# One PSUM bank moved from the layers of a chunk to the transposes, which then run three steps ahead

**Profile.** How to read it: one execution, slowest core, us unless ns; L and a number is a source line. 1 busy time by engine, 2 the same in 40 slices (tenths; PEclk the granted TensorE clock), 3 DMA queues, 4 the chain that set the end, 5 groups by cost and what they waited for, 6 DMA issues and landing times.

```text
span 2185.5 us, 33758 instructions
## 1 busy us (share of the span) xinstructions
PE 2121.7 (97%) x13556; PEld 1186.1 (54%) x13556; DVE 1162.7 (53%) x2412; ACT 480.1 (22%) x874; POOL 47.6 (2%) x114
## 2 busy tenths in 40 slices
PE   5899999999999999999999999999999999999998
PEld 4777888875444444544444444454454444444444
DVE  6887777764434433433553684475353353344356
ACT  7887777632101101200210110010000000000000
POOL 0000000000000000100000000000000000000000
PEclk9999999999999999999999999999999999999999
DMA  9999989893663564577256366547636745646693
GB/s 333 351 324 310 292 287 279 261 326 120 245 251 132 193 240 184 180 258 260 82 220 234 153 219 244 211 158 270 260 121 224 263 164 215 257 183 232 250 369 133
DMA packets 114169, 507.58 MB, mean 232 GB/s; under 512 B 12768, under 2 KB 18272, under 8 KB 70112
## 3 DMA queue, kind: packets, MB, share of 16 engines
q1 hardware_dynamic: 112096, 499.14, 63.5%
q0 software_dynamic: 1920, 6.29, 0.9%
HBM read 434.08 MB, written 71.30 MB: 231 GB/s over the span
## 4 chain that ended last, share of the span: by engine, by line
PE 86%; DVE 8%; ACT 3%; issue 2%; ACTq 0%; POOL 0%; DVEq 0%; POOLq 0%
PE bank L1008 26%; PE bank L1009 26%; PE bank L1010 26%; ACT ysum L563 2%; PE bank L1019 2%; DVE blocks L735 2%; DVE blocks L729 2%; PE bank L1089 2%; PE bank L1080 2%; PE bank L1104 2%; ACT blocks L595 1%; PE bank L1137 1%; DVE y_part L769 0%; DVE y_part L758 0%; PE bank L1135 0%
## 5 line engine op out<-in xcount | busy, mean ns | idle before, releaser
L1008 PE MATMUL bank<-blocks,x_parts 128*128 128x512 f16 (+1 forms) x3836 | 1181.3, 323 | 40.8 <-DVE blocks L735 40.5
L1009 PE MATMUL bank<-blocks,x_parts 128*128 128x512 f16 (+1 forms) x3836 | 1180.4, 322 | 0.0
L1010 PE MATMUL bank<-blocks,x_parts 128*128 128x512 f16 (+1 forms) x3836 | 1179.7, 322 | 0.0
L769 DVE SCALAR_TENSOR_TENSOR y_part<-bank,x_undo,y_part 128x512 f32<-128x512 f32 x545 | 408.4, 749 | 720.8 <-PE bank L1010 720.8
L1008 PEld LDWEIGHTS bank<-blocks,x_parts 128*128 128x128 f16 x3836 | 375.6, 98 | 350.9 <-DVE blocks L735 48.7
L1009 PEld LDWEIGHTS bank<-blocks,x_parts 128*128 128x128 f16 x3836 | 375.8, 98 | 297.3 <-issue 21.9
L1010 PEld LDWEIGHTS bank<-blocks,x_parts 128*128 128x128 f16 x3836 | 375.8, 98 | 292.1
L649 ACT ACTIVATE x_parts<-x_f,x_scale 128x512 f16<-128x512 f32 x80 | 57.7, 722 | 663.1 <-DVE x_scale L712 663.1
L735 DVE TENSOR_TENSOR blocks<-bank,blocks 128x512 f16<-128x512 f32 x256 | 171.9, 685 | 52.0 <-ACT blocks L595 51.4
L1019 PE MATMUL bank<-ident,blocks 128*128 128x128 f32 x1024 | 157.0, 277 | 14.3 <-DVE blocks L729 14.3
L595 ACT ACTIVATE blocks<-bank 128x512 f16<-128x512 f32 x256 | 150.6, 595 | 66.2 <-PE bank L1019 63.9
(11 more groups left out here) (86 smaller groups left out, 778.6 us busy)
## 6 DMA issues: line engine op xcount, KB each, us to landing
blocks<-adjT SPq DMA_DIRECT2D x343, 1024.0 KB, 4.8
blocks<-adj SPq DMA_DIRECT2D x128, 512.0 KB, 6.0
adjT<-blocks SPq DMA_DIRECT2D x256, 256.0 KB, 5.1
x_f<-x POOLq DMA_DIRECT2D x16, 256.0 KB, 5.2
x<-x_f POOLq DMA_DIRECT2D x8, 256.0 KB, 3.9
result<-x_f SPq DMA_DIRECT2D x8, 256.0 KB, 4.6
mat<-mats SPq DMA_DIRECT2D x1, 704.0 KB, 12.7
vec<-rowvecs SPq DMA_DIRECT2D x1, 256.0 KB, 5.5
```

What stands on the lines that cost most here:

```text
L769: nc.vector.scalar_tensor_tensor(y_part[:, i, :], src, x_undo[:, s % 2, c:c + 1], y_part[:, i, :], ALU.mult, ALU.add).then_inc(s_evict, 1)
L1008: nc.tensor.matmul(to, x_parts[:, s % 2, k, 0, :], head, start=start, stop=False)
L1009: nc.tensor.matmul(to, x_parts[:, s % 2, k, 0, :], tail, start=False, stop=False)
L1010: return nc.tensor.matmul(to, x_parts[:, s % 2, k, 1, :], head, start=False, stop=stop)
```

**Old kernel.**

- time, median of three runs: 2187.06 us
- profiled execution, its own time: 2187.28 us
- span of its trace: 2185.5 us
- TensorE matmuls: 2121.7 us busy, 97% of the span
- VectorE: 1162.7 us, 53%
- ScalarE: 480.1 us, 22%
- granted TensorE clock, mean: 0.999
- one tail (line 735): 0.685 us
- one head (line 595): 0.595 us

**Reference program.**

```python
def mlp(x, W1, b1, W2, b2, W3, b3):
    a = jax.nn.leaky_relu
    return a(a(a(x @ W1 + b1) @ W2 + b2) @ W3 + b3)

def L0(u):                       # v, u over three rounds
    for _ in range(3):
        v = mlp(adj @ u, *uv)
        u = mlp(adj @ v, *vu)
    return v
def L1(x):                       # A = a*adj + (1-a)*I, rows divided by their sum
    return relu((inv_degree[:, None] * A @ x) @ W.T + b)
def L2(x):
    return x @ W_self.T + (adj @ x) @ W_neigh.T + b
def L3(x):
    h = relu(adj @ (f1[:, None] * (adj @ (x @ W1))))
    return adj @ (f2[:, None] * (adj @ (h @ W2)))
x = layernorm(x + L0(x))
x = layernorm(x + L1(x))
x = layernorm(x + L2(x))
x = layernorm(x + L3(x))
```

**Change tried.** The transposed pieces get four banks in place of three, the fourth being `m1`, and a transpose is issued three pieces ahead of the multiply in place of two. In the first pass the broadcast of the row factors and the second layer of a chunk write `m0`, which the first and third layers use already; the chunk that ends the pass still has its second layer in `m1`. The waits follow the bank: the first layer waits for the row factors to be copied out, and the broadcast waits for the chunk before to be finished.

```diff
--- before.py
+++ after.py
@@ -21,8 +21,8 @@
 SLOTS = 14
 ASM_SLOT = NATS * NAT // BLOCK
 HOLD_SLOT = ASM_SLOT + RING // ROWS
-LEAD = 2
-TURNED = 3
+LEAD = 3
+TURNED = 4
 REGIONS = 3
 ACCS = 5
 
@@ -323,7 +323,7 @@
         rstd = sb("rstd", [P, ROWS], f32)
 
         banks = [bank(f"bank{b}") for b in range(8)]
-        turned = banks[0:TURNED]
+        turned = banks[0:3] + banks[7:8]
         acc0 = banks[3]
         gathered = banks[4:6]
         acc = banks[0:ACCS]
@@ -615,7 +615,7 @@
                 act.wait_ge(s_mm2, nth(MLP, s, f % CHUNKS))
                 if f:
                     act.wait_ge(s_lin, f)
-                nc.scalar.activation(h2[:, :], m1[:, :], ACT.Prelu, bias=column(STAGES[s][:2] + "_b2"),
+                nc.scalar.activation(h2[:, :], (m0 if f < CHUNKS - 1 else m1)[:, :], ACT.Prelu, bias=column(STAGES[s][:2] + "_b2"),
                                      alpha=SLOPE).then_inc(s_h2, 1)
 
             def layer3(f):
@@ -681,7 +681,7 @@
                         x_head(i - 1)
                     if (j, q) == (3, 4):
                         act.wait_ge(s_bcast, i + 1)
-                        nc.scalar.activation(undo_row[:, i, :], m1[:, :], ACT.Copy).then_inc(s_undo, 1)
+                        nc.scalar.activation(undo_row[:, i, :], m0[:, :], ACT.Copy).then_inc(s_undo, 1)
 
             for n in range(-1, NPROD + STEPS):
                 for f, at in finishing(n):
@@ -1074,6 +1074,8 @@
                 pe.wait_ge(s_z, f + 1)
                 if k > 1:
                     pe.wait_ge(s_h1, k - 1)
+                if f < CHUNKS:
+                    pe.wait_ge(s_undo, f + 1)
                 if f and f < CHUNKS:
 
                     pe.wait_ge(s_new, f)
@@ -1082,11 +1084,9 @@
             def layer2(f):
                 s = f // CHUNKS
                 pe.wait_ge(s_h1, nth(MLP, s, f % CHUNKS))
-                if f < CHUNKS:
-                    pe.wait_ge(s_undo, f + 1)
-                elif nth(MLP, s, f % CHUNKS) > 1:
+                if f >= CHUNKS and nth(MLP, s, f % CHUNKS) > 1:
                     pe.wait_ge(s_h2, nth(MLP, s, f % CHUNKS) - 1)
-                nc.tensor.matmul(m1[:, :], m(STAGES[s][:2] + "_W2"), h1[:, :], start=True, stop=True).then_inc(s_mm2, 1)
+                nc.tensor.matmul((m0 if f < CHUNKS - 1 else m1)[:, :], m(STAGES[s][:2] + "_W2"), h1[:, :], start=True, stop=True).then_inc(s_mm2, 1)
 
             def m2_free(f):
 
@@ -1156,9 +1156,9 @@
                     if (j, q) == (3, 2):
                         pe.wait_ge(s_diag, ROWS * (i + 1))
                         if i:
-                            pe.wait_ge(s_h2, i)
+                            pe.wait_ge(s_new, i)
                         for r in range(ROWS):
-                            last = nc.tensor.matmul(m1[:, r * P:(r + 1) * P], ones[:, :], diag[:, r, :],
+                            last = nc.tensor.matmul(m0[:, r * P:(r + 1) * P], ones[:, :], diag[:, r, :],
                                                     start=True, stop=True)
                         last.then_inc(s_bcast, 1)
                     pe.wait_ge(s_tail, g + 1)
```

**After the run.** Run time stayed within half a per cent, down by 0.25%.

The changed kernel takes 2181.71 us, median of ten runs (2180.8 to 2183.1), against 2187.11 us for the kernel before (ten runs). The ratio is 0.9975, with a 95% interval of 0.9965 to 0.9985: 5.4 us faster. The profiled execution took 2181.41 us, its span 2179.6 us.

The account below looks back on a forecast made before the run. TensorE was taken to bound the kernel from about 430 us on, latency the first pass from 100 us. Of a 21.6 us ceiling of tail waits 12 us were counted: 2187 - 12 = 2175 us, within 2165 to 2185.

Parts of the forecast that it names:

- the forecast's figure: In the first pass, 12 us won, a little over half of the 21.6 us of TensorE's waits on tails.
- TensorE bounds the time behind the first pass: From about 430 us to the end TensorE is the limit, so first-pass gains or losses reach the end one for one.
- Sharing one bank between the steps of the layers costs nothing: In the first pass, a chunk's layers already wait on one another, so sharing their bank should cost nothing.
- The DMA was taken as the limit up to 100 us: First pass up to 100 us: DMA share 1.00 at 349 GB/s, so a deeper lead cannot buy much there.
- One step more covers most of the waits: TensorE's tail waits, 100 to 430 us: 21.6 us in 39 waits; one step covers most, not the longest; 12 us won.
- The sample wait: Near 255 to 257.48 us: ScalarE's 1.14 us scaling delays the next head, leaving TensorE idle 1.64 us; more lead would help.
- The rival of a slower time: First pass: transposes behind VectorE's 1.27 us scaling cost TensorE 0.1 us for three scalings per 32 tiles; about 2197 us; slower 0.06.

**Why the direction was right and the size was not.**

**The main cause.** The third step of lead won 5.4 us, not 12, because the steps of a chunk's layers hold ScalarE and VectorE at fixed places in their program order. ScalarE's wait for transposes fell by 21.1 us between 100 and 430 us, and its waits at the layer steps rose by 22.8 us; the three tiles of each later chunk that hold these steps kept their length on TensorE to 0.01 us. With the layers' matmuls one piece earlier in TensorE's order, and the split of the layers' result (the new `x`) into head and tail (a float16 value and the rest) two pieces later in ScalarE's and VectorE's, the changed kernel fell from 2181.71 to 2157.51 us; with the same moves but only two steps of lead it took 2169.48 us. So with the steps out of its way the lead is worth 12.0 us. That this is also the forecast's figure is chance, as it was counted for a kernel with the steps in place.

**TensorE bounds the time behind the first pass, so what the pass wins reaches the end one for one.** Right. The point where TensorE issues the last in-pass second layer came 5.40 us earlier (423.26 to 417.86 us), and the whole time fell by 5.4 us.

**Sharing one bank between the steps of the layers costs nothing.** Right. With the shared bank but only two steps of lead the kernel took 2186.33 us against 2186.8 us.

**The DMA was taken as the limit up to 100 us.** This step failed. The prediction read a DMA share of 1.00 at 349 GB/s, from 60 to 100 us, as full, and put the gain up to 100 us at next to nothing. There the share went to 1.02 and the rate to 367 GB/s, and 3.4 of the 5.4 us were won by 71 us, in the first four tiles, which have no layers. The kernel before itself moved 382 GB/s from 40 to 70 us, at a share of 1.01. With the layers' matmuls earlier and the split later, the stretch from 60 to 100 us ran at 392 GB/s with a share of 1.03. The Trainium skill, "Perfetto Trace Analysis", section "Identifying the Most-Contended Engine", says to judge the DMA by HBM utilization, since with sixteen engines occupancy misleads. The trace agrees: the share hardly moved while the rate rose by an eighth, from 349 to 392 GB/s.

**"One step more covers most of the waits" was the step that failed on size.** The prediction took the 21.6 us of TensorE's waits on tails (VectorE's float16 rests of the transposed pieces) between 100 and 430 us, 0.55 us on average, as the ceiling and counted 12 us, a little over half, as won. That total fell only to 16.4 us, and the time won behind the first four tiles was 2.0 us. (The pass ends later than 430 us, with its last tail near 468, but only 1.1 us of such waits lie there.) What it had not asked is what sets the length of the tiles in which the waits lie. Behind the first chunk 23.5 of 27.8 us of them lie in the second and third tile of a chunk, where the layers' steps run, and these tiles did not get shorter: in the third chunk they took 14.43 and 11.67 us before, and 14.44 and 11.67 us after (from one tile's last tail to the next). Moving the split of the new `x` alone made the second of them 9.94 us. So the direction was right in part by luck: over half of the gain came from the stretch that was taken as full, and only 2.0 us from the one for which 12 us were counted.

**The sample wait was misread.** TensorE's stand of 1.64 us at 257.48 us was put down to ScalarE's scaling of a quarter tile. After the change ScalarE did that scaling 1.1 us earlier in relation to TensorE, and TensorE still stood 1.57 us. The head of the awaited piece had been written by 254.25 us, a microsecond before that scaling began. Its tail was next in VectorE's own order, 5.31 us after the bias of layer 3, in both kernels, and that bias itself waited 1.30 us for TensorE's third layer. The lead shortens none of that.

**The rival of a slower time, transposes that stand behind VectorE's scaling.** Its mechanism is there, its price is not: TensorE's transposes waited for that scaling 13 times in place of once up to 440 us. Nine of the twelve new waits, 3.1 of 3.8 us, lie in tiles that kept their length to 0.01 us, so they cost nothing there; the other three, 0.7 us, lie in the first chunk, whose tiles got shorter all the same.

**What to carry to other kernels.**

A deeper lead helps only as far as the next instruction in program order that waits for something the lead does not move: before raising it, read where in the loop the waits lie, and list the other in-order steps with a wait of their own. When a producer's lead grows by a step, shift the rarer steps between the same engines with it (the matmul earlier, or its reader later); here that was worth 24.2 us, over four times the lead itself, and 17.4 us without the deeper lead. A total of waits is no price list: ask of each stretch what sets its length.

**What the runs showed that was not expected.**

With the layers' steps moved, the waits understated what was won. From the kernel before to the changed one with both moves TensorE's waits on tails up to 440 us went from 39.6 us in 59 times to 16.1 us in 18, which is 23.5 us, while the time fell by 29.3 us (2186.8 to 2157.51). In the timeline a 128-column matmul is 0.22 us long but the next starts 0.056 us later, so after the last matmul the engine shows as busy for some 0.16 us longer than it takes a new one. An estimate from that, 41 waits fewer at 0.16 us, is 6.6 us, enough for the gap of 5.8 us. The wait of the weight loads on the same tails fell by 34.0 us (47.4 to 13.4).

The lead alone left three tiles of each later chunk as long on TensorE as before, within 0.01 us, while the waits on tails in them fell by 5.7 us (27.3 to 21.6). The work did not set that length, as the third tile got up to 2.0 us shorter when the split of the new `x` moved: a chain of waits between engines did. A length that does not move at all, while the waits in it do, is a sign of such a chain.
